# Small loads, first context splits and expert 2's high half put elsewhere in a fused perceiver layer

### What is the reference?

```python
def xattn(x, context):        # 16 heads of 32; context is 1601 x 384 per batch
    q = x @ Wq.T + bq; k = context @ Wk.T + bk; v = context @ Wv.T + bv
    attn = softmax(q k^T * SCALE)
    return (attn v) @ Wo.T + bo
def attn(x):                  # linear attention, feature map elu + 1
    ...
def ffn(inputs):              # 8 experts, the best 2 of each row
    logits = einsum('bsd,ed->bse', inputs, Wg)
    topw, sel = top_k(logits, 2); topw = softmax(topw)
    cw = sum(one_hot(sel, 8) * topw[..., None], axis=-2)
    y = einsum('bsd,eod->bseo', inputs, We) + be
    return einsum('bseo,bse->bso', y, cw)
x = x + xattn(layernorm(x), ctx_768)
x = x + attn(layernorm(x))
x = x + ffn(layernorm(x))
```

### Which lines change?

SyncE issues the four loads of small rows (three bias rows and the value bias) right behind the query weight, ahead of the key weight and the context. VectorE scales the biases before it makes the weights' remainders, and it makes the remainders of all three blocks of the first context, two of which GpSimd made before. In the tail ScalarE makes expert 2's high half ahead of the copy of the gates' weights (`cwt`), and TensorE turns those weights ahead of the second expert's tile 3.

```diff
             pe.wait_ge(lo2_ok, NW + 2)
             second_expert(2)
-            second_expert(3)
             pe.wait_ge(cw_ok, 1)
             pe.wait_ge(acc_ok, 1)
             nc.tensor.transpose(banks[:, ODD, 0:P], cwp.rearrange("p t e -> p (t e)"), ident).then_inc(cwt_full, 1)
+            second_expert(3)
             second_expert(0)
...
+            def expert_high(j, p):
+
+                i = NW + 2 + p
+                act.wait_ge(moe_full, j * 8 + (4 * p + 4))
+                act.wait_ge(st_in[i % 2], j * 16 + 16 * (i // 2 + 1))
+                nc.scalar.mul(slot_of(i)[0], stages[i % 2], WS).then_inc(hi2_ok, 1)
+
+            expert_high(0, 0)
             act.wait_ge(cwt_full, 1)
             nc.scalar.copy(cwt, banks[:, ODD, 0:P]).then_inc(cwt_ok, 1)
-            with act.Fori(0, (E - 2) // 2) as j:
+            expert_high(0, 1)
+            with act.Fori(1, (E - 2) // 2) as j:
                 for p in range(2):
-                    act.wait_ge(moe_full, j * 8 + (4 * p + 4))
-                    i = NW + 2 + p
-                    act.wait_ge(st_in[i % 2], j * 16 + 16 * (i // 2 + 1))
-                    nc.scalar.mul(slot_of(i)[0], stages[i % 2], WS).then_inc(hi2_ok, 1)
+                    expert_high(j, p)
...
                 sp.dma_start(wq_raw[:, k, :], wq[:, k, :]).then_inc(wq_in[k], 16)
-            sp.dma_start(wk_raw, wk).then_inc(wk_in, 16)
-            for k in range(KC):
-                sp.dma_start(raw[:, k, :], ctxt[0, :, k, :]).then_inc(raw_in[k], 16)
             sp.dma_start(braw[:, 0, :], bq).then_inc(small_in, 16)
             sp.dma_start(braw[:, 1, :], bk).then_inc(small_in, 16)
             sp.dma_start(braw[:, 2, :], bq2).then_inc(small_in, 16)
             sp.dma_start(bvr[:], bvp).then_inc(small_in, 16)
+            sp.dma_start(wk_raw, wk).then_inc(wk_in, 16)
+            for k in range(KC):
+                sp.dma_start(raw[:, k, :], ctxt[0, :, k, :]).then_inc(raw_in[k], 16)
...
-            for k in range(1, KC):
-                split_lo(pool, k, 0, k + 1)
             pool.wait_ge(w_lo_ok, KD)
             nc.gpsimd.memset(k3[:, :, TP:], 0).then_inc(setup_ok, 1)
...
+            dve.wait_ge(small_in, 16 * 4)
+            nc.vector.tensor_scalar(bvs[:], bvr[:], WS, None, ALU.mult)
+            nc.vector.tensor_scalar(bqk[:], braw[:, 0:2, :], WS, None, ALU.mult).then_inc(bias_ok, 1)
             for k in range(KD):
                 first_low(dve, wq_raw[:, k], (w_mem[:, 0, k], w_mem[:, 1, k]), k)
             first_low(dve, wk_raw, (wkv_hi[:, 0], wkv_lo[:, 0]), KD)
-            dve.wait_ge(small_in, 16 * 4)
-            nc.vector.tensor_scalar(bvs[:], bvr[:], WS, None, ALU.mult)
-            nc.vector.tensor_scalar(bqk[:], braw[:, 0:2, :], WS, None, ALU.mult).then_inc(bias_ok, 1)
-            dve.wait_ge(ctx_hi_ok, 1)
-            nc.vector.tensor_tensor(ctx_lo[:, 0, 0, :], raw[:, 0, :], ctx_hi[:, 0, 0, :], ALU.subtract).then_inc(ctx_lo_first, 1)
+            for k in range(KC):
+                dve.wait_ge(ctx_hi_ok, k + 1)
+                nc.vector.tensor_tensor(ctx_lo[:, 0, k, :], raw[:, k, :], ctx_hi[:, 0, k, :],
+                                        ALU.subtract).then_inc(ctx_lo_ok if k else ctx_lo_first, 1)
             dve.wait_ge(bias_ok, 1)
```

### What did one profiled run look like?

The page is one execution under the profiler, slowest core; times in us unless marked ns, Lnnn a source line. Parts: engine busy times, 40 slices in busy tenths (PEclk is TensorE's granted clock), DMA queues, the critical chain, the costliest instruction groups (busy, mean ns, idle before and its releaser), DMA issues.

```text
span 730.2 us, 17972 instructions
## 1 busy us (share of the span) xinstructions
PE 700.3 (96%) x7465; PEld 530.2 (73%) x7465; DVE 551.7 (76%) x901; ACT 477.8 (65%) x731; POOL 316.9 (43%) x119
## 2 busy tenths in 40 slices
PE   5899999999999999999999999989998799999998
PEld 2587888888888888888888888878775556653443
DVE  6757878778787887878788877869888867856552
ACT  5437868877887888788789778878857733112120
POOL 2307545755763574467347536833323344100000
PEclk9999999999999999999999999999999979999999
DMA  8432373436237344723643473554443121103301
GB/s 318 168 75 70 81 236 89 110 87 205 69 79 217 88 106 90 213 70 77 207 96 82 89 228 71 130 138 128 127 127 78 51 72 58 59 1 116 108 7 57
DMA packets 41182, 81.76 MB, mean 112 GB/s; under 512 B 21616, under 2 KB 21744, under 8 KB 39440
## 3 DMA queue, kind: packets, MB, share of 16 engines
q1 hardware_dynamic: 41104, 80.66, 40.0%
HBM read 38.38 MB, written 1.05 MB: 54 GB/s over the span
## 4 chain that ended last, share of the span: by engine, by line
PE 80%; DVE 8%; SPq 5%; DMA 3%; issue 3%; ACT 2%; POOL 0%; ACTq 0%; DVEq 0%; POOLq 0%
PE banks L329 64%; PE banks L1108 6%; PE banks L1131 5%; SPq L363 2%; DMA bvr<-in_bvp 1%; DMA kv_mem<-kst 1%; DVE probs L1422 1%; DVE tile_mx L1410 1%; SPq L352 1%; PE banks L1116 1%; DVE kv_mem L1403 1%; PE banks L546 1%; PE banks L1121 1%; PE banks L529 1%; PE banks L466 1%
## 5 line engine op out<-in xcount | busy, mean ns | idle before, releaser
L1043 POOL TENSOR_TENSOR pp<-probs,pp 124x1664 f16<-124x1664 f32 x63 | 210.8, 3346 | 266.1 <-ACT pp L1280 266.1
L329 PE MATMUL banks<-wkv_hi,ctx_hi 128*124 128x256 f16 (+1 forms) x624 | 171.8, 275 | 0.0
L329 PE MATMUL banks<-wkv_hi,ctx_lo 128*124 128x256 f16 (+1 forms) x624 | 170.1, 273 | 0.0
L329 PE MATMUL banks<-wkv_lo,ctx_hi 128*124 128x256 f16 (+1 forms) x624 | 170.1, 273 | 0.0
L1410 DVE TENSOR_REDUCE tile_mx<-banks 124x128 f32<-124x1664 f32 x64 | 121.0, 1890 | 50.0 <-PE banks L1108 50.0
L329 PE MATMUL banks<-ctx_hi,wkv_hi 128*128 128x403 f16 x384 | 128.6, 335 | 2.6 <-DVE q_all L1499 2.6
L329 PE MATMUL banks<-ctx_hi,wkv_lo 128*128 128x403 f16 x384 | 128.4, 334 | 0.0
L329 PE MATMUL banks<-ctx_lo,wkv_hi 128*128 128x403 f16 x384 | 128.4, 334 | 0.0
L1422 DVE TENSOR_TENSOR probs<-banks,mx_row 124x1664 f32<-124x1664 f32 x63 | 118.3, 1878 | 2.2 <-ACT mx_row L1271 1.6
L1284 ACT ACTIVATE probs<-probs 124x1664 f32<-124x1664 f32 x63 | 100.3, 1591 | 18.9 <-DVE probs L1422 18.7
L1280 ACT CAST pp<-probs 124x1664 f16<-124x1664 f32 x63 | 99.4, 1577 | 0.0
(11 more groups left out here) (172 smaller groups left out, 1035.4 us busy)
## 6 DMA issues: line engine op xcount, KB each, us to landing
ctx_raw<-in_ctxt SPq DMA_DIRECT2D x24, 806.0 KB, 6.5
kv_mem<-kst SPq DMA_DIRECT2D x192, 100.8 KB, 2.2
kv_mem<-zt_hi SPq DMA_DIRECT2D x128, 100.8 KB, 2.2
ctx_raw<-in_we SPq DMA_DIRECT2D x8, 1024.0 KB, 4.9
kv_mem<-zt_lo SPq DMA_DIRECT2D x64, 100.8 KB, 2.2
q<-q_all SPq DMA_DIRECT2D x96, 16.0 KB, 1.9
xs<-in_x SPq DMA_DIRECT2D x4, 256.0 KB, 4.4
kv_mem<-in_wq SPq DMA_DIRECT2D x4, 256.0 KB, 6.0
```

The costliest lines, as they stand in the source:

```text
L329: mm = nc.tensor.matmul(dst, (lh, ll)[a], (rh, rl)[b], start=first and i == 0, stop=last and i == n - 1)
L1043: nc.gpsimd.tensor_tensor(p_lo, pair_of(n), p_hi, ALU.subtract).then_inc(p_lo_ok, 1)
```

### How fast was the old version?

| | before |
|---|---|
| median of 3 runs | 733.84 us (732.37 to 733.92) |
| the profiled execution's own time, span | 732.31 us, 730.2 us |
| mean granted TensorE clock | 0.992 of full speed |
| TensorE (PE) busy | 700.3 us, 96% of the span |
| VectorE (DVE), ScalarE (ACT), GpSimd (POOL) busy | 551.7, 477.8, 316.9 us |
| the chain that ended last, by engine | PE 80%, DVE 8%, SP's queue 5%, DMA 3%, issue 3%, ACT 2% |
| last piece of that chain | from 664.51 us: 62.48 us of PE L329 |

### What happened to the run time?

Faster: a run takes 0.67% less time than it did.

The changed kernel takes 729.14 us (median of 7 runs, 725.32 to 730.88) against 733.63 us before (7 runs, 732.37 to 733.92). The ratio is 0.9933, 95% interval 0.9906 to 0.9960: 4.5 us less. So the two traces show only 1.4 us of gain. The seven runs of the changed kernel go with TensorE's mean granted clock, which is on record for each: 725.32 us at 0.995, 725.83 at 0.993, 727.01 and 729.14 at 0.991, 730.36 to 730.88 at 0.988.

The account below looks back on a forecast made before the run. TensorE was taken to bound the kernel, busy 96% of the span, so only its idle could be won. 733.84 - 2.58 - 1.58 = 729.7 us; it predicted 729.8 us, range 728.2 to 732.0.

Parts of the forecast that it names:

- The forecast's two terms: TensorE's idle ahead of the key projection, 2.58 us, and its idle in the tail before 664.51 us, 1.58 us, both removed.
- The start: all of an idle of 2.58 us goes: TensorE's wait for VectorE between queries and key projection, 24.65 to 27.23 us, was to vanish entirely, 2.58 us.
- The floor at 24.65 us, where the queries end: At the start, VectorE's first query remainder was to be ready near 23.7 us, before TensorE ends the queries at 24.65.
- The small rows push the context back by 0.75 us: At the start, small rows loaded ahead were to make the last context block 0.75 us later, ScalarE's half ending about 21.2.
- the forecast 23: At the start, all three context splits on VectorE were to end near 23 us.
- The feared delay of 7.5 us: At the start, tiny packets hold the transfer queue, the last context block comes 7.5 us later: about 735.5 us; slower 0.03.
- A split takes 1.70 us when GpSimd is quiet: At the start, VectorE's context split, 4.89 us beside GpSimd's splits, was taken to last 1.70 us undisturbed.
- The key stacking moves forward by as much: After the start, key stacking begins from the query remainders and was to come earlier by the same 2.58 us.
- The rival that this wait swallows the gain: At the stacked keys: if they do not follow, only the tail's part stays, 732.3 us; no separate chance given.
- The tail: 1.58 us: In the tail, with expert 2's high half made earlier, TensorE was to find the additions done, saving 1.58 us of idle.

### Why was the prediction right in its total, and where a step of it missed?

The main cause: the change takes away two stretches in which TensorE stood idle behind VectorE, 2.58 us ahead of the first key product and 1.58 us ahead of expert 2's first. With products that nothing reads put into two long waits for keys, which hold TensorE's clock there, the changed kernel took 726.97 us and the kernel before 732.04, 5.07 less; without that fill it was 729.14 against 733.63, 4.5 less, inside the forecast range of 728.2 to 732.0. At equal clock the gain stays: in the runs with the fill whose mean granted clock was 0.994 or 0.995 the kernel before took 730.76 us (median of 4) and the changed kernel 726.45 (2 runs), 4.3 less. The forecast's two terms sum to 4.16.

- **The start: all of an idle of 2.58 us goes.** Right in mechanism, and near in size in the profile: the first key product started at 24.38 us instead of 27.23. Both halves of the edit are needed. With GpSimd making two of the splits again it started at 26.18, right behind GpSimd's end at 26.09; with the small rows loaded late again it started at 26.45, behind three splits that could begin only at 20.31.
- **The floor at 24.65 us, where the queries end.** This step missed. The forecast took the end of the query products for a fixed point, so that all of the idle ahead of the keys, and no more, would go. In the profile of the changed kernel they ended at 23.07, and TensorE still waited 1.31 us for VectorE. The first 16 query products took 5.22 us in the profile before and 3.63 after, with the same work; over the other kernels they ranged from 3.63 to 6.04. Before, VectorE's lateness hid this; now it reaches the keys, which started anywhere from 23.81 to 25.33 us in three kernels with the whole start changed, and at 27.23 to 27.77 in three with the start as before. So from profile to profile the term is anywhere from 1.9 to 4.0 us, and that 2.85 came so near to 2.58 is luck in part.
- **The small rows push the context back by 0.75 us.** No run shows this push. In the profile of the changed kernel the last context block's high half started 1.26 us later (20.17 instead of 18.91), but over all profiles it started at 18.49 to 20.17 with the rows ahead of the context and at 18.91 to 19.35 with the rows behind it. The three splits ended at 23.58, near the forecast 23. The feared delay of 7.5 us, by which the kernel would have become slower, did not come.
- **A split takes 1.70 us when GpSimd is quiet.** Right: 1.84 us. Most of the 4.89 us before was waiting: VectorE's split ended 1.70 us behind GpSimd's end at 24.73. The Trainium skill ("SBUF — State Buffer", Who interferes with whom) says that the two engines share a pair of ports as a lock held for a whole instruction, which a VectorE instruction with two inputs in SBUF needs while GpSimd reads SBUF. The traces agree: beside GpSimd such an instruction took 3.62 us instead of 1.75, while one that read PSUM and one SBUF tile kept its 0.7.
- **The key stacking moves forward by as much.** Nearly: in the profiles of the changed kernel and the one before, 2.85 us of lead at the first keys were 2.43 at the scores behind the first long wait for stacked keys (61.83 instead of 64.26). The rival that this wait swallows the gain is refuted: with the start's part alone, and the fill in the waits, the kernel took 727.64 us, 4.40 less than the kernel before with the same fill.
- **The tail: 1.58 us.** Right, slightly small: from the last of the gates' products to the last addition it took 79.67 us instead of 81.41, 1.74 less. With the tail's part alone it was 79.66 and with the start's part alone 81.43, so the two parts act where they were put; nothing gave the tail's part back, as forecast.
- **What the forecast left out: the clock.** In the profiled execution of the changed kernel TensorE's granted clock fell behind two waits for keys, near 62 and 487 us, and 21 products that take 2.5 us took 4.17 and 4.82. With the scores that is 4.6 us, as large as the whole gain; a shorter stretch at the lower clock near 590 us gave 1.2 back (24 products there took 6.40 us instead of 7.62). That is why this trace, of the slowest of the seven runs, shows only 1.4 us of gain. Products that nothing reads, put into these waits, kept the clock at 1.00, and the time fell from 729.14 to 726.97 us; the four runs then lay within 1.1 us, where the seven without them spread from 725.32 to 730.88 with their mean granted clock. That the median of those seven came within 0.7 us of the forecast is luck in part: it hung on the clock that the middle run had.

The medians of the two parts, with the long waits filled, don't add up: 4.40 us for the start and 2.32 for the tail against 5.07 for both. Most of this goes with the clock, which varies outside the two waits too: between 575 and 595 us every profile has a stretch at the lower level, of differing length. Among the runs with a mean granted clock of 0.994 or 0.995 and the waits filled, the kernel before took 730.76 us by the median, the start's part alone 727.26 (2 runs), the tail's part alone 729.24 (4 runs) and both 726.45: 3.5 and 1.5 against 4.3. For the 0.7 us that is left the first query products may answer: in the profile of the start alone they were quick (keys at 23.81), in that of both together not (25.33). That the runs behind the medians differ in the same way is argued, not shown. Where they are not, products start 0.43 us apart, the pace that the lower clock gives the same shape near 589 us, while the rows print a granted clock of 1.00 for them; why some executions have up to a dozen such products and others none stays open. It stays open too why the clock fell at waits where the kernel before kept it with idle of nearly the same length.

### What carries over to other kernels?

An engine that helps another may cost more than it gives: two splits given to GpSimd took 6.45 us, and VectorE, which makes one in 1.84 when GpSimd is quiet, stood behind them. Tiny loads that an early instruction needs belong ahead of large ones in the queue when the engine works in order, and a copy that waits for a late result belongs behind work that is ready. Where a change is worth less than 1%, look at the granted clock by stretch in both profiles before reading a difference of spans, and compare runs whose mean granted clock is the same.

### What did the runs show of the hardware that was not expected?

- TensorE's clock fell to its lower level after idle of 2.13 and 2.73 us in one profile and held after 1.71 and 2.83 us in another; with 24 and 36 small products in the same waits it held in every profile taken.
- The first 16 query products, 512 columns each, took 3.63 to 6.04 us. Those that took long started 0.43 us apart, as the same shape does near 589 us at a granted clock of 0.50, though the rows print 1.00 for them.
- VectorE's scaling of a 128x4 tile took 1.87 us beside GpSimd's splits and 0.16 us without them. It ended at 21.55 us, about where the first of GpSimd's two splits would end by half of their 6.45 us from 18.28; the next scaling, of 128x8, then took 0.16.
